# Means of q and k over the heads: computed once per batch and added on VectorE, in place of products added to every tile

## The diff under test

The two means are computed once per batch, right after the projection, into two PSUM banks (4 for q, 5 for k): 16 and 4 matmuls. ACT copies them to SBUF, into `nn` and the new `k_mean`, between the tiles of the first convolution. The second convolution then accumulates the products alone. DVE evacuates each tile (`with_mean`): one scalar_tensor_tensor adds the bias and the mean and writes `qb`; ACT squares it as before. DVE's low parts of the layer's normalised input (`normalise(..., 2)`) move from before the first `final_k` to between the two, and ACT's high parts (`high_part(..., 2, ...)`) from before the second convolution into the first q tile, behind its third `make_hi` and the norm. The rotated part stays in its PSUM bank instead of going to `tb`, so PE now waits for the whole rotation (`t_sum`) before it writes that bank again. The waits on `cv_mm` become waits on `w_used` (the last weight tile used), on `qb_ready` and on `qsq_ready`.

```diff
@@ -163,6 +163,7 @@
         m.qf = sb("qf", [P, MQ, T], scope=scope)
         m.kf = sb("kf", [P, MK, T], scope=scope)
         m.rq = sb("rq", [P, MQ, NC, 2], scope=scope)
+        m.k_mean = sb("k_mean", [P, T], scope=scope)
         with ExitStack() as inner:
             m.qph = sb("qph", [P, MQ, T + 2], F32R, inner)
             m.qpl = sb("qpl", [P, MQ, T + 2], F32R, inner)
@@ -175,7 +176,6 @@
             m.nn = sb("nn", [P, T], scope=inner)
             m.rn = sb("rn", [P, T], scope=inner)
             m.ta = sb("ta", [P, T], scope=inner)
-            m.tb = sb("tb", [P, T], scope=inner)
         with ExitStack() as inner:
             m.oh = sb("oh", [P, MQ, T], F32R, inner)
             m.ol = sb("ol", [P, MQ, T], F32R, inner)
@@ -265,9 +265,10 @@
     s.qkv_scaled = sem("qkv_scaled")
     s.vt_mm = sem("vt_mm")
     s.v_tok = sem("v_tok")
+    s.mean_mm = sem("mean_mm")
+    s.mean_copied = sem("mean_copied")
     s.c1_hi = sem("c1_hi")
     s.c1_lo = sem("c1_lo")
-    s.cv_mm = sem("cv_mm")
     s.qb_ready = sem("qb_ready")
     s.qsq_ready = sem("qsq_ready")
     s.nm_mm = sem("nm_mm")
@@ -1565,6 +1566,7 @@
 PAD = TAPS - 1
 C2_PER = MQ * TAPS // 4
 (B_CV, B_NM, B_ROT, B_V) = (2, 4, 5, 6)
+(B_QMEAN, B_KMEAN) = (4, 5)
 (B_S, B_PT, B_O) = (0, 4, 6)
 ATT_ARRAYS = 7
 N_UNITS = MQ * NC
@@ -1622,14 +1624,21 @@
                 mm = split3(pe, m.ps[:, 0, :], hi, lo, m.xh[:, k, :], m.xl[:, k, :], k == 0, k == KX - 1)
         mm.then_inc(s.w_used, 1)
 
+    def mean(bank, sel, first, xh, xl, tiles):
+        for t in range(tiles):
+            pe.wait_ge(s.pre_lo, row + (first + t + 1))
+            pe.matmul(m.ps[:, bank, :], sel, padded(xl, t, PAD), start=t == 0, stop=False)
+            mm = pe.matmul(m.ps[:, bank, :], sel, padded(xh, t, PAD), start=False, stop=t == tiles - 1)
+        mm.then_inc(s.mean_mm, 1)
+
+    mean(B_QMEAN, m.sel[:, 1, :], 0, m.qph, m.qpl, MQ)
+    mean(B_KMEAN, m.sel[:, 0, :], MQ, m.kph, m.kpl, MK)
     pe.wait_ge(s.pads_zeroed, (b + 1) * N_PADS)
     for i in range(NF):
         if i < 2:
             pe.wait_ge(s.v_copied, b * 2 + 2)
         elif i >= 4:
             pe.wait_ge(s.c1_lo, row + (i - 3))
-        if i == 0:
-            pe.wait_ge(s.pre_lo, row + NF)
         xh, xl, t = (m.qph, m.qpl, i) if i < MQ else (m.kph, m.kpl, i - MQ)
         for k in range(TAPS):
             x = TAPS * i + k
@@ -1656,19 +1665,11 @@
                 tile_split(pe, s, o.at, first_n + x // 4)
             hi, lo = w_part(m, first_n + x // 4, x % 4)
             t, k = divmod(x, TAPS)
-            mm = split3(pe, out, hi, lo, padded(m.q1h, t, k), padded(m.q1l, t, k), x == 0, False)
+            mm = split3(pe, out, hi, lo, padded(m.q1h, t, k), padded(m.q1l, t, k), x == 0, x == MQ * TAPS - 1)
             if x % 4 == 3:
                 mm.then_inc(s.w_used, 1)
             if x == 7:
                 norm(o.f + (f - 1), (f - 1) % 2)
-        add_mean(out, m.sel[:, 0, :], m.kph, m.kpl, MK)
-
-    def add_mean(out, sel, xh, xl, tiles):
-        for t in range(tiles):
-            pe.matmul(out, sel, padded(xl, t, PAD), start=False, stop=False)
-            mm = pe.matmul(out, sel, padded(xh, t, PAD), start=False, stop=t == tiles - 1)
-        mm.then_inc(s.cv_mm, 1)
-
     def norm(count, parity):
 
         pe.wait_ge(s.qsq_ready, count + 1)
@@ -1680,7 +1681,8 @@
                 mm = pe.matmul(m.ps[:, B_NM, 2 * c:2 * c + 2], m.qsq[:, parity, c * P:(c + 1) * P], m.blk[:, 0:P:HD],
                                start=True, stop=True)
         mm.then_inc(s.nm_mm, 1)
-        pe.wait_ge(s.t_sin, count + 1)
+        if count:
+            pe.wait_ge(s.t_sum, count)
         pe.matmul(m.ps[:, B_ROT, :], m.rot[:, :], m.qb[:, parity, :], start=True, stop=True).then_inc(s.rot_mm, 1)
 
     pe.wait_ge(s.att_loaded, (b + 1) * 16 * ATT_ARRAYS)
@@ -1694,16 +1696,15 @@
                 tile_split(pe, s, at, first_n + x // 4)
             hi, lo = w_part(m, first_n + x // 4, x % 4)
             tt, k = divmod(x, TAPS)
-            mm = split3(pe, out, hi, lo, padded(m.k1h, tt, k), padded(m.k1l, tt, k), x == 0, False)
+            mm = split3(pe, out, hi, lo, padded(m.k1h, tt, k), padded(m.k1l, tt, k), x == 0, x == MK * TAPS - 1)
             if x % 4 == 3 or x == MK * TAPS - 1:
                 mm.then_inc(s.w_used, 1)
-        add_mean(out, m.sel[:, 1, :], m.qph, m.qpl, MQ)
         if t:
             norm(row, 0)
     for i in range(MQ // 2):
         o = AttBody(pe, b, i)
         for f in range(2):
-            pe.wait_ge(s.qsq_ready, o.f + (f - 1))
+            pe.wait_ge(s.qb_ready, o.f + (f - 1))
             conv_q(o, f)
     first = number(pe, b * N_UNITS)
     pairs = number(pe, b * MQ)
@@ -1812,19 +1813,17 @@
                 act.activation(padded(dst, t, PAD), m.ps[:, i % 4, :], ACT.Identity,
                                bias=m.att_b[:, i:i + 1]).then_inc(s.c1_hi, 1)
         make_hi(act, m, s, at, A_C1 + k + RING)
-    for k in range(KX):
-        high_part(act, m, s, b, 2, k)
+        if k < 2:
+
+            act.wait_ge(s.mean_mm, b * 2 + (k + 1))
+            act.activation((m.nn, m.k_mean)[k][:, :], m.ps[:, (B_QMEAN, B_KMEAN)[k], :], ACT.Copy).then_inc(s.mean_copied, 1)
     act.activation(m.causal_r[:, :], m.causal[:, :], ACT.Copy).then_inc(s.mask_ready, 1)
     for v in range(2):
         act.wait_ge(s.vt_mm, b * 2 + (v + 1))
         act.activation(m.vtok[:, :, v * P:(v + 1) * P], m.ps[:, B_V + v, :].rearrange("p (c d) -> p c d", c=NC),
                        ACT.Copy).then_inc(s.v_tok, 1)
 
-    def squares(count, parity, bias, first=False):
-        act.wait_ge(s.cv_mm, count + 1)
-        if not first:
-            act.wait_ge(s.t_sum, count - 1)
-        act.activation(m.qb[:, parity, :], m.ps[:, B_CV + parity, :], ACT.Identity, bias=bias).then_inc(s.qb_ready, 1)
+    def squares(count, parity):
         act.wait_ge(s.qb_ready, count + 1)
         act.activation(m.qsq[:, parity, :], m.qb[:, parity, :], ACT.Square).then_inc(s.qsq_ready, 1)
 
@@ -1837,7 +1836,7 @@
     for t in range(MK):
         for k in range(2):
             make_hi(act, m, s, at, A_KC2 + 2 * t + k + RING)
-        squares(row + t, t, m.att_b[:, NF + t:NF + t + 1], True)
+        squares(row + t, t)
     norm(row)
     for i in range(MQ // 2):
         o = AttBody(act, b, i)
@@ -1846,7 +1845,10 @@
                 make_hi(act, m, s, o.at, A_C2 + C2_PER * f + k + RING)
                 if k == 2:
                     norm(o.f + (f - 1))
-            squares(o.f + f, f, column(m.att_b, number(act, i * 2 + (NF + MK + f))))
+                    if i == 0 and f == 0:
+                        for kx in range(KX):
+                            high_part(act, m, s, b, 2, kx)
+            squares(o.f + f, f)
     norm(row + (NF - 1))
 
     first = number(act, b * N_UNITS)
@@ -1923,7 +1925,14 @@
         hi, lo, t = (m.q1h, m.q1l, i) if i < MQ else (m.k1h, m.k1l, i - MQ)
         dve.scalar_tensor_tensor(padded(lo, t, PAD), m.ps[:, i % 4, :], m.att_b[:, i:i + 1],
                                  padded(hi, t, PAD).bitcast(F32), ALU.add, ALU.subtract).then_inc(s.c1_lo, 1)
-    normalise(dve, m, s, b, 2)
+
+    def with_mean(count, parity, mean, bias, last_tile):
+
+        dve.wait_ge(s.w_used, at.tiles + (last_tile + 1 + RING))
+        if count - row >= 2:
+            dve.wait_ge(s.qsq_ready, count - 1)
+        dve.scalar_tensor_tensor(m.qb[:, parity, :], m.ps[:, B_CV + parity, :], m.att_b[:, NF + bias:NF + bias + 1], mean[:, :],
+                                 ALU.add, ALU.add).then_inc(s.qb_ready, 1)
 
     def rotated(count, parity, dst):
 
@@ -1931,9 +1940,9 @@
         dve.wait_ge(s.q_final, count + 1)
         dve.tensor_tensor(m.ta[:, :], m.qb[:, parity, :], m.cos[:, :], ALU.mult).then_inc(s.t_cos, 1)
         dve.wait_ge(s.rot_mm, count + 1)
-        dve.tensor_tensor(m.tb[:, :], m.ps[:, B_ROT, :], m.sin[:, :], ALU.mult).then_inc(s.t_sin, 1)
+        dve.tensor_tensor(m.ps[:, B_ROT, :], m.ps[:, B_ROT, :], m.sin[:, :], ALU.mult).then_inc(s.t_sin, 1)
         dve.wait_ge(s.t_sin, count + 2)
-        dve.tensor_tensor(dst, m.ta[:, :], m.tb[:, :], ALU.add).then_inc(s.t_sum, 1)
+        dve.tensor_tensor(dst, m.ps[:, B_ROT, :], m.ta[:, :], ALU.add).then_inc(s.t_sum, 1)
 
     def inverse_norm(count, cols, dst):
 
@@ -1961,9 +1970,14 @@
 
     dve.wait_ge(s.att_loaded, (b + 1) * 16 * ATT_ARRAYS)
 
+    dve.wait_ge(s.mean_copied, (b + 1) * 2)
     for t in range(MK):
-        final_k(row + t, t, t)
+        with_mean(row + t, t, m.nn, t, A_KC2 + 2 * t + 1)
+    final_k(row, 0, 0)
+    normalise(dve, m, s, b, 2)
+    final_k(row + 1, 1, 1)
     for t in range(MQ):
+        with_mean(row + MK + t, t % 2, m.k_mean, MK + t, A_C2 + C2_PER * (t + 1) - 1)
         final_q(row + MK + t, t % 2, t)
 
     first = number(dve, b * N_UNITS)
```

## The program it belongs to

```python
q_pre, k_pre = (q, k)                     # after x @ w_qkv.T
q = conv(conv(q, qc1_w, qc1_b, N_HEADS), qc2_w, qc2_b, 1)    # causal, 3 taps
k = conv(conv(k, kc1_w, kc1_b, N_KV), kc2_w, kc2_b, 1)
q_mean = q_pre.reshape(B, S, N_HEADS, HEAD_DIM).mean(axis=2) # 16 heads of 64
k_mean = k_pre.reshape(B, S, N_KV, HEAD_DIM).mean(axis=2)    # 4 heads of 64
q = q.reshape(B, S, N_HEADS, HEAD_DIM) + 0.5 * k_mean[:, :, None, :]
k = k.reshape(B, S, N_KV, HEAD_DIM) + 0.5 * q_mean[:, :, None, :]
q = l2norm(q); k = l2norm(k) * key_temp
q = rope(q, cos, sin); k = rope(k, cos, sin)
```

## Where the time went without the edit

| | before |
|---|---|
| median of 3 runs | 2791.31 us (2790.16 to 2792.41) |
| the profiled execution, its own time | 2792.17 us |
| span of its trace | 2790.3 us |
| PE busy | 2687.1 us (96%), 15534 matmuls |
| DVE, ACT, POOL busy | 1939.3 us (70%), 1465.8 us (53%), 1444.3 us (52%) |
| DMA | 347.90 MB, mean 125 GB/s |
| chain that ended last | PE 83%, DVE 10%, ACT 4%, issue 2% |

### One profiled run, no edit

How to read it: one execution, slowest core, us unless ns; L and a number is a source line. 1 busy time by engine, 2 the same in 40 slices (tenths; PEclk the granted TensorE clock), 3 DMA queues, 4 the chain that set the end, 5 groups by cost and what they waited for, 6 DMA issues and landing times.

```text
span 2790.3 us, 42727 instructions
## 1 busy us (share of the span) xinstructions
PE 2687.1 (96%) x15534; PEld 2145.5 (77%) x15534; DVE 1939.3 (70%) x2956; ACT 1465.8 (53%) x2999; POOL 1444.3 (52%) x1046
## 2 busy tenths in 40 slices
PE   6999999999999899999999999999999998999998
PEld 4788888888887678767877888888888786786687
DVE  4899999999993442254478999999999725412534
ACT  5655555555655442284375555555555554324733
POOL 3576666666660234354465666667666403333543
PEclk9999999999999999999999999999999999999999
DMA  3344444444434322213624444444444352222064
GB/s 103 132 148 148 148 148 157 149 149 147 160 120 129 89 83 80 78 48 112 186 86 154 146 165 149 148 145 150 148 148 148 110 151 75 83 81 80 5 173 129
DMA packets 163214, 347.90 MB, mean 125 GB/s; under 512 B 19648, under 2 KB 21440, under 8 KB 162496
## 3 DMA queue, kind: packets, MB, share of 16 engines
q1 hardware_dynamic: 156096, 334.57, 37.7%
q10 hardware_dynamic: 6912, 10.61, 1.1%
HBM read 342.09 MB, written 3.01 MB: 124 GB/s over the span
## 4 chain that ended last, share of the span: by engine, by line
PE 83%; DVE 10%; ACT 4%; issue 2%; POOL 0%; DMA 0%; ACTq 0%; DVEq 0%
PE ps L332 15%; PE ps L334 15%; PE ps L333 15%; PE ps L982 4%; PE ps L1004 4%; PE ps L1006 4%; PE ps L1005 4%; PE ps L970 3%; PE ps L987 3%; PE ps L1393 3%; PE ps L1394 3%; PE ps L958 2%; DVE ps L1182 2%; PE ps L1720 2%; DVE s_tok L1236 2%
## 5 line engine op out<-in xcount | busy, mean ns | idle before, releaser
L427 POOL TENSOR_TENSOR w_lo<-raw,w_hi 128x512 fp32r<-128x512 f32 x576 | 844.7, 1475 | 662.8 <-ACT w_hi L420 662.4
L420 ACT ACTIVATE w_hi<-raw 128x512 fp32r<-128x512 f32 (+1 forms) x660 | 412.7, 627 | 521.3 <-PE ps L334 280.4
L332 PE MATMUL ps<-xl,w_hi 128*128 128x512 f32 x1472 | 597.8, 406 | 16.6 <-DVE xl L504 6.4
L334 PE MATMUL ps<-xh,w_hi 128*128 128x512 f32 x1472 | 577.3, 392 | 0.0
L333 PE MATMUL ps<-xh,w_lo 128*128 128x512 f32 x1472 | 575.7, 391 | 0.0
L1182 DVE TENSOR_TENSOR_SCAN ps<-eL,ident 128x512 f32<-128x512 f32 x256 | 458.4, 1791 | 0.5
L1091 ACT ACTIVATE Xd<-Xk,to_end 128x64 f32<-128x64 f32 x768 | 222.0, 338 | 355.7 <-DVE Xk L1174 355.7
L1294 POOL TENSOR_TENSOR yacc<-yacc,ysq 128x512 f32<-128x512 f32 x112 | 145.0, 1295 | 433.0 <-ACT ysq L1110 433.0
L332 PEld LDWEIGHTS ps<-xl,w_hi 128*128 128x128 f32 x1472 | 277.9, 189 | 80.8 <-issue 11.6
L334 PEld LDWEIGHTS ps<-xh,w_hi 128*128 128x128 f32 x1472 | 277.5, 189 | 62.3
L333 PEld LDWEIGHTS ps<-xh,w_lo 128*128 128x128 f32 x1472 | 278.5, 189 | 56.6 <-issue 3.0
(11 more groups left out here) (238 smaller groups left out, 4934.1 us busy)
## 6 DMA issues: line engine op xcount, KB each, us to landing
raw<-in_wf SPq DMA_DIRECT2D x576, 256.0 KB, 4.2
eL<-step_decay SPq DMA_DIRECT2D x128, 512.0 KB, 4.2
eC<-chunk_decay SPq DMA_DIRECT2D x128, 384.0 KB, 4.6
raw<-in_wi SPq DMA_DIRECT2D x168, 256.0 KB, 2.7
q_scale<-in_q_scales SPq DMA_DIRECT2D x84, 256.0 KB, 3.4
xn<-in_x ACTq DMA_DIRECT2D x2, 1024.0 KB, 6.1
fx<-in_x ACTq DMA_DIRECT2D x2, 1024.0 KB, 5.2
out_x<-xo ACTq DMA_DIRECT2D x8, 256.0 KB, 2.5
```

The lines of the kernel that those rows point to most:

```text
L332: pe.matmul(out, hi, xlo, start=first, stop=False)
L334: return pe.matmul(out, hi, xhi, start=False, stop=last)
L420: act.activation(m.w_hi[:, n % RING, :], src, ACT.Copy).then_inc(s.hi_ready, 1)
L427: pool.tensor_tensor(m.w_lo[:, n % RING, :], src, m.w_hi[:, n % RING, :].bitcast(F32), ALU.subtract).then_inc(s.lo_ready, 1)
```

## Timing with the edit

Change in run time: -0.61%.

| | before | after |
|---|---|---|
| median of the runs | 2791.86 us (2790.16 to 2793.00) | 2774.61 us (2773.47 to 2775.77) |
| ratio, 95% interval | | 0.9939 (0.9922 to 0.9956) |
| span of the trace | 2790.3 us | 2772.8 us |
| PE busy, matmuls | 2687.1 us, 15534 | 2666.7 us, 15446 |

What follows compares the result with a forecast made beforehand. It took PE to set the pace where the change acts. From 2791.3 us it took 20.6 for removed matmuls and 2.4 for the hole, and added 1 for DVE's evacuation: 2769.3 us, predicted as 2769, between 2764 and 2776.

Steps and rivals of the forecast that it cites:

- 44 matmuls per batch: Second convolution: selector matmuls fall from 64 to 20 per batch, each worth 0.234 us; 20.6 us saved over both batches.
- The hole behind the projection: PE's 1.47 us wait for evacuation after the projection, to be covered by the means; 1.2 us per batch gained.
- the evacuation of the first q tile: DVE, busy with low parts and reciprocal, reaches the bank late; PE loses 0 to 2 us per batch, 0.5 counted.
- The strongest way to the other side: DVE's evacuation lags in all 20 tiles, PE waiting 1.3 us each, 26 us in all, giving 2795 us.

## Afterwards

### Why the prediction was right in the main, and where it was too high

It said 2769 us, between 2764 and 2776; the kernel took 2774.6. It is faster by 17.3 us, where 22.0 were forecast.

**The main cause is the 44 matmuls per batch that PE no longer runs.** The prediction priced each at 0.234 us, the distance between two starts, and not at its record of 398 ns: 20.6 us in all. It holds. With the 44 put back in the changed kernel, all in the place of the means, it took 2796.4 us, 21.8 us more, and the trace gives 14.91 us for 64 of them, 0.233 us each, so 20.5 us for the 88 of both batches. With 20 kept in their old places the kernel before took 2775.7 us, 16 us less than with all 64.

**The hole behind the projection was covered, and a little more.** The prediction counted 1.2 us per batch for the means that move into PE's wait of 1.47 us. With the means held back until the v tiles were evacuated, their start moved by 1.6 us; so some 3.2 us for both batches in place of 2.4. Only the stage shows this: that kernel's total, 2775.5 us, is hardly above 2774.6, because its clock stayed up at the first q tile, which gave the 1.6 us back.

**The step that was mis-sized is the evacuation of the first q tile.** The prediction saw the chain: DVE stands in the low parts until ACT's high parts come, then has the reciprocal of the second k tile ahead of it, and reaches the bank late. It called that nearly or just covered, 0 to 2 us per batch, and counted 0.5. It is 3.05 us per batch, 6.1 us for both, shown by the kernel with the high parts one weight tile earlier: the wait goes and the time falls to 2768.2 us. The term thus lies outside its own bounds; the measured time stays in the range because the range was wider than these bounds. Two sizes were off. DVE reaches the bank only at 1041.43 us, as PE ends the 24 matmuls of the next tile that it can run without the squares; the evacuation, the squares and the hops between the engines then make PE wait 1.2 us. And behind the wait the clock fell to 1.2 GHz: rotation and five matmuls at half speed are another 1.6 us, which the prediction did not count at all. With the means held back, the same wait came with the clock up, and the next norm followed 1.59 us sooner. The rest, 0.27 us, is the norm itself, which takes 1.05 us after a wait and 0.79 without one.

**The sum with the measured sizes:** 2791.9 - 20.5 - 3.2 + 6.1 = 2774.3 us, beside 2774.6 measured. From the projection's last product to the last norm these sizes give 8.8 us per batch and the trace 8.53; no run followed up the difference.

**The strongest way to the other side did not happen.** It had DVE's evacuation late in every tile. After the first q tile the norms come every 18.54 us, 0.89 us sooner than before, with no wait, and DVE is idle for 6.13 us before it evacuates the second q tile; with the high parts earlier even the first tile has none.

**What the move of the high and low parts is worth depends on where it ends.** Kept ahead of the k tiles, as before, ACT's high parts delay a weight tile once the k tiles are short: PE waited 0.81 us in the kernel with 20 matmuls kept. With the low parts between DVE's work on the two k tiles and the high parts behind the third weight tile, as in the change, the first q tile is evacuated late. With DVE's low parts behind both k tiles, ACT's high parts wait for DVE and hold ACT's weight tiles up, and PE waits 5.03 us (2781.5 us in all). With the high parts one weight tile earlier in the first q tile, PE waits for neither.

What stays open: why the clock falls after 1.2 us of waiting in the changed kernel and stays up after the same wait in the kernel that also waits ahead of the means. The length of a wait alone does not decide it, since behind the projection waits of 1.47 us (kernel before) and 1.42 us (means held back) left the clock at 1.00. No run varied that alone.

### What to carry to other kernels

Price a matmul on a busy PE by the distance to the next start, not by its record, and check that the engines which had time behind the removed ones (here ACT's weight tiles in the k tiles) still have it. Where work is moved to fill a gap, follow it on both engines that share it: an operation that must wait blocks everything behind it in its engine's program, weight tiles included. And a wait of PE of about a microsecond can be followed by a fall of its clock that costs as much again, though it need not.

### What the hardware showed

After a wait of 1.2 us behind continuous matmuls at 2.4 GHz, the granted clock of the changed kernel was 0.51 from 1044 to 1046 us and 1.00 again from 1048 us, in a stretch in which PE was busy throughout; matmuls of 512 columns started 0.43 us apart there and 0.23 us apart at a clock of 1.00. In the kernel that waited ahead of the means the same wait of 1.2 us was followed by a clock of 1.00, as were its wait of 1.42 us behind the projection and that of 1.47 us in the kernel before. After 5.03 us, in the kernel with the low parts behind both k tiles, it was 0.60 and then 0.55.

The Trainium skill ("TensorE: Matmul & The Clock Gate", Wait — 56ns, not 53.3ns?) gives 426.7 ns from start to start at 512 columns and 1.2 GHz, and 215.7 ns at 2.4 GHz. These traces agree with the first (0.43 us); at 2.4 GHz they show 0.233 us for these fp32 products, so the measured distance is the one to count with.
